# Turning the normalised x of an expert by DMA instead of by TensorE

## The edit

The normalised x of experts 1 to 7 is cut into its high and low f16 part while it still lies in token order (step 13), in a new buffer x_cut. Eight DMA transposes, issued by SyncE, write both parts to one of two xT buffers. Expert 0 keeps its transposes on TensorE. The loops over experts 1 to 6 take two experts in each round, so that the buffer is known when the program is built.

```diff
-        xT = sb("xT2", [P, 2, KT, CH], F16)
+        x_cut = sb("x_cut", [P, 2, TT, D], F16)
+        xT = sb("xT2", [P, 2, 2, KT, CH], F16)
...
-        TURN_AT = {FT - 1: [0, 1], FT: [2, 3]}
+        X_CUT_AT = NORM_AT + 1
...
+            def turn_x(e, buf):
+
+                sp.wait_ge(x_low, e * TT)
+                settle(sp, sp_gate)
+                sp.wait_ge(x_high, e * TT)
+                settle(sp, sp_gate)
+                if later(e - 1):
+                    sp.wait_ge(hidden_ready, (e - 1) * FT)
+                    settle(sp, sp_gate)
+                for part in (HI, LO):
+                    for t in range(TT):
+                        sp.dma_start_transpose(out=xT[:, buf, part, :, t * P:(t + 1) * P], in_=x_cut[:, part, t]
+                                               ).then_inc(x_turned, DMA)
+
+            def expert(e, buf):
+                for k in range(PAIRS):
+                    load_pair(e, k)
+                turn_x(e, buf)
...
+            def x_cut_high(e):
+                if later(e - 1):
+                    act.wait_ge(x_turned, (e - 1) * 2 * TT * DMA)
+                for t in range(TT):
+                    act.wait_ge(normed, e * TT + t + 1)
+                    act.copy(x_cut[:, HI, t], x_norm[:, t]).then_inc(x_high, 1)
...
-                    if more and f in TURN_AT:
-                        for kt in TURN_AT[f]:
-                            turned_high(e + 1, kt)
+                    if more and f == X_CUT_AT:
+                        x_cut_high(e + 1)
...
+            def x_cut_low(e):
+                for t in range(TT):
+                    dve.wait_ge(x_high, (e - 1) * TT + t + 1)
+                    dve.tensor_tensor(x_cut[:, LO, t], x_norm[:, t], x_cut[:, HI, t], ALU.subtract).then_inc(x_low, 1)
...
-            def first(e, f):
+            def first(e, buf, f):
                 if f == 0:
-                    pe.wait_ge(turned_lo, (e + 1) * KT)
+                    if later(e):
+                        pe.wait_ge(x_turned, e * 2 * TT * DMA)
+                    else:
+                        pe.wait_ge(turned_lo, KT)
...
-                    if more and f in TURN_AT:
-                        for kt in TURN_AT[f]:
-                            turn(e + 1, kt)
```

More of the change, by code:

```diff
@@ L1060, in feed_phase @@
         turned, turned_hi, turned_lo = sem("turned2"), sem("turned2_hi"), sem("turned2_lo")
+        x_high, x_low, x_turned = sem("x_high"), sem("x_low"), sem("x_turned")
+        sp_gate = sem("sp_gate")
         hidden_ready = sem("hidden_ready")
@@ L1070, in feed_phase, with in_pairs @@
         STEPS = FT + 2
-        def turn_bank(e, kt):
-            return 6 + kt % 2 if later(e) else kt
+        def in_pairs(eng, step):
+            with eng.Fori(0, E // 2 - 1) as i:
+                step(i * 2 + 1, 1)
+                step(i * 2 + 2, 0)
         PROJECT_AT = {3: 0, 5: 1, 7: 2, 9: 3}
         NORM_AT = 12
-        TURN_AT = {FT - 1: [0, 1], FT: [2, 3]}
+        X_CUT_AT = NORM_AT + 1
         OWN_CUTS = {False: {0: [2], 1: [3], 2: [4, 5], 3: [6, 7]}, True: {1: [PAIRS - 1]}}
@@ L1092, in load_pair @@
                 load_weight_pair(sp, s, io, keep, e, k)
+            def turn_x(e, buf):
[14 more added lines that the diff above has]
+                turn_x(e, buf)
             for k in range(STAGES, PAIRS):
                 load_pair(0, k)
-            with sp.Fori(1, E) as e:
-                for k in range(PAIRS):
-                    load_pair(e, k)
+            expert(1, 1)
+            with sp.Fori(1, E // 2) as i:
+                expert(i * 2, 0)
+                expert(i * 2 + 1, 1)
             for t in range(TT):
@@ L1160, in cut_high, with turned_high @@
                                scale=WEIGHT_SCALE).then_inc(w_high, 1)
-            def turned_high(e, kt):
-                act.wait_ge(turned, e * KT + kt + 1)
-                act.copy(xT[:, HI, kt], ps[:, turn_bank(e, kt)]).then_inc(turned_hi, 1)
+            def turned_high(kt):
+                act.wait_ge(turned, kt + 1)
+                act.copy(xT[:, 0, HI, kt], ps[:, kt]).then_inc(turned_hi, 1)
+            def x_cut_high(e):
[4 more added lines that the diff above has]
+                    act.copy(x_cut[:, HI, t], x_norm[:, t]).then_inc(x_high, 1)
             def frame(e, more):
@@ L1180, in frame @@
                         cut_high(e + 1, CUT_AT[f])
-                    if more and f in TURN_AT:
-                        for kt in TURN_AT[f]:
-                            turned_high(e + 1, kt)
+                    if more and f == X_CUT_AT:
+                        x_cut_high(e + 1)
             cut_high(0, 0)
             for kt in range(KT):
-                turned_high(0, kt)
+                turned_high(kt)
             cut_high(0, 1)
             frame(0, True)
-            with act.Fori(1, E - 1) as e:
-                frame(e, True)
+            in_pairs(act, lambda e, buf: frame(e, True))
             frame(E - 1, False)
@@ L1233, in normalize, with turned_low @@
                                       ALU.subtract, ALU.mult).then_inc(normed, 1)
-            def turned_low(e, kt):
-                dve.wait_ge(turned_hi, e * KT + kt + 1)
-                dve.tensor_tensor(xT[:, LO, kt], ps[:, turn_bank(e, kt)], xT[:, HI, kt], ALU.subtract).then_inc(turned_lo, 1)
+            def turned_low(kt):
+                dve.wait_ge(turned_hi, kt + 1)
+                dve.tensor_tensor(xT[:, 0, LO, kt], ps[:, kt], xT[:, 0, HI, kt], ALU.subtract).then_inc(turned_lo, 1)
+            def x_cut_low(e):
+                for t in range(TT):
+                    dve.wait_ge(x_high, (e - 1) * TT + t + 1)
+                    dve.tensor_tensor(x_cut[:, LO, t], x_norm[:, t], x_cut[:, HI, t], ALU.subtract).then_inc(x_low, 1)
             def add_b2(e):
@@ L1280, in frame @@
                         normalize(e + 1)
-                    if more and f in TURN_AT:
-                        for kt in TURN_AT[f]:
-                            turned_low(e + 1, kt)
+                    if more and f == X_CUT_AT:
+                        x_cut_low(e + 1)
                     if f == 1 and not later(e):
@@ L1296, in _ @@
             for kt in range(KT):
-                turned_low(0, kt)
+                turned_low(kt)
             cut_low(0, 1)
             frame(0, True)
-            with dve.Fori(1, E - 1) as e:
-                frame(e, True)
+            in_pairs(dve, lambda e, buf: frame(e, True))
             frame(E - 1, False)
@@ L1315, in project @@
                         pe.wait_ge(keep["o_first_loaded"], 2 * DMA)
[L1316 to L1319, removed]
+                if later(e) or t >= 2:
                     pe.wait_ge(x_new_done, e * TT + t - 1)
@@ L1325, in project, with turn @@
                 ins.then_inc(projected, 1)
-            def turn(e, kt):
+            def turn(kt):
                 if kt == 0:
[L1329 to L1333, removed]
+                    pe.wait_ge(normed, TT)
                 for t in range(TT):
-                    ins = pe.transpose(ps[:, turn_bank(e, kt), t * P:(t + 1) * P], x_norm[:, t, kt * P:(kt + 1) * P], ident[:])
+                    ins = pe.transpose(ps[:, kt, t * P:(t + 1) * P], x_norm[:, t, kt * P:(kt + 1) * P], ident[:])
                 ins.then_inc(turned, 1)
-            def first(e, f):
+            def first(e, buf, f):
                 if f == 0:
-                    pe.wait_ge(turned_lo, (e + 1) * KT)
+                    if later(e):
+                        pe.wait_ge(x_turned, e * 2 * TT * DMA)
+                    else:
+                        pe.wait_ge(turned_lo, KT)
                 if f % 2 == 0:
@@ L1346, in first @@
                 for n, (kt, a, b) in enumerate(steps):
-                    ins = pe.matmul(ps[:, 4 + f % 2], w1c[:, f // 2, a, kt, (f % 2) * P:(f % 2 + 1) * P], xT[:, b, kt],
+                    ins = pe.matmul(ps[:, 4 + f % 2], w1c[:, f // 2, a, kt, (f % 2) * P:(f % 2 + 1) * P], xT[:, buf, b, kt],
                                     start=(n == 0), stop=(n == len(steps) - 1))
@@ L1362, in second, with frame @@
                     ins.then_inc(slice_used, 1)
-            def frame(e, more):
+            def frame(e, buf, more):
                 for f in range(STEPS):
                     if f < FT:
-                        first(e, f)
+                        first(e, buf, f)
                     if more and f in PROJECT_AT:
                         project(e + 1, PROJECT_AT[f])
-                    if more and f in TURN_AT:
-                        for kt in TURN_AT[f]:
-                            turn(e + 1, kt)
                     if f >= 2:
@@ L1378, in _ @@
             for kt in range(KT):
[L1379 to L1383, removed]
+                turn(kt)
+            frame(0, 0, True)
+            in_pairs(pe, lambda e, buf: frame(e, buf, True))
+            frame(E - 1, (E - 1) % 2, False)
 def build(nc, io):
```

## What the kernel has to compute

```python
x = x + _L0_xattn_ref(_layernorm(x), ctx_1024, ctx_1024, mask_Bx1xSxS2_bf1, w_q, w_k, w_v, w_o, rel_emb)
# _L0_ffn_ref on _layernorm(x); E = 8, T = 512, D = 512, F = 2048
tokens = x.reshape(E, T, D)
h = jnp.einsum('etd,edf->etf', tokens, w1) + b1[:, None, :]
h = jax.nn.gelu(h)
y = jnp.einsum('etf,efd->etd', h, w2) + b2[:, None, :]
# x + y
```

## Baseline

| | |
|---|---|
| time, median of 3 | 2107.98 us (2106.82 to 2109.37) |
| the profiled execution | 2107.98 us, span 2106.4 us |
| PE busy | 2072.5 us, 98% |
| DVE busy | 1477.7 us, 70% |
| ACT busy | 1262.6 us, 60% |
| POOL busy | 257.3 us, 12% |
| DMA, mean over the span | 123 GB/s |

### Profiler output for the unedited kernel

One profiled execution on the slowest core, in us unless ns is written; L12 is line 12 of the kernel. 1 busy time (PEld: TensorE's weight loads), 2 busy tenths in 40 slices (PEclk: granted clock), 3 DMA queues, 4 the chain that ended last, 5 costly groups with the idle time before them and its releaser, 6 DMA issues. The chain is left out here.

```text
span 2106.4 us, 44956 instructions
## 1 busy us (share of the span) xinstructions
PE 2072.5 (98%) x14482; PEld 1164.2 (55%) x14482; DVE 1477.7 (70%) x2467; ACT 1262.6 (60%) x2199; POOL 257.3 (12%) x547
## 2 busy tenths in 40 slices
PE   8999999999999999999999999799999999999999
PEld 5455546666666666666666666444444444444444
DVE  5655538888888888888888888565455555545442
ACT  4333339999999999999999999433233232323221
POOL 1100001211221121121121121100000000000000
PEclk9999999999999999999999999899999999999999
DMA  7766574333333333433433333353333343423200
GB/s 214 201 169 171 142 212 145 109 104 116 117 104 110 123 104 106 124 106 102 128 104 103 124 109 95 131 189 122 128 117 127 117 139 105 160 103 126 80 21 20
DMA packets 261813, 259.41 MB, mean 123 GB/s; under 512 B 152272, under 2 KB 202576, under 8 KB 261712
## 3 DMA queue, kind: packets, MB, share of 16 engines
q1 hardware_dynamic: 241744, 213.62, 32.7%
q0 software_dynamic: 20032, 45.30, 7.1%
HBM read 216.20 MB, written 42.47 MB: 123 GB/s over the span
## 5 line engine op out<-in xcount | busy, mean ns | idle before, releaser
L879 DVE CUSTOM_DVE_ANT_0 biased<-ps_attend,skew 128x1024 f32<-128x1024 f32 x512 | 624.2, 1220 | 117.7 <-PE ps_attend L975 98.0
L916 ACT ACTIVATE probs<-biased,neg_max 128x1024 f32<-128x1024 f32 x512 | 588.1, 1149 | 71.0 <-DVE neg_max L879 53.2
L992 PE MATMUL ps_attend<-exchange,probs 128*128 128x128 f32 x4096 | 553.3, 275 | 4.6 <-ACT probs_T L929 1.1
L992 PEld LDWEIGHTS ps_attend<-exchange,probs 128*128 128x128 f32 x4096 | 472.7, 141 | 138.6 <-ACT probs_T L929 29.7
L1175 ACT ACTIVATE hidden<-ps_feed,b1T 128x512 f32<-128x512 f32 x128 | 88.0, 687 | 506.5 <-PE ps_feed L1347 506.4
L1347 PE MATMUL ps_feed<-xT,w_cut 128*128 128x512 f16 x1536 | 349.8, 379 | 1.4 <-DVE xT L1237 1.4
L1357 PE MATMUL ps_feed<-w_cut,h_cut 128*128 128x512 f16 x1536 | 350.9, 379 | 0.0
L929 ACT COPY probs_T<-ps_attend 128x512 f32<-128x512 f32 x576 | 321.1, 568 | 15.2 <-PE ps_attend L992 15.2
L975 PE MATMUL ps_attend<-k_parts,q_parts 128*128 128x512 f16 x1024 | 310.0, 385 | 4.4 <-issue 3.6
L895 DVE COPY probs_T<-ps_attend 128x512 f32<-128x512 f32 x448 | 304.3, 679 | 1.3 <-PE ps_attend L992 1.2
L955 PE MATMUL ps_attend<-probs_T,v_head 128*32 128x256 f32 x4096 | 273.7, 385 | 0.6 <-DVE o_head L868 0.6
(11 more groups left out here) (92 smaller groups left out, 1554.4 us busy)
## 6 DMA issues: line engine op xcount, KB each, us to landing
weights_in<-in_w SPq DMA_DIRECT2D x128, 512.0 KB, 4.2
skew<-rel_scratch SPq DMA_DIRECT2D x64, 960.0 KB, 4.7
q_parts<-q_scratch SPq DMA_DIRECT2D x128, 128.0 KB, 2.6
k_parts<-k_scratch SPq DMA_DIRECT2D x128, 128.0 KB, 2.8
c_in<-in_ctx SPq DMA_DIRECT2D x8, 1024.0 KB, 6.1
x_in<-in_x POOLq DMA_DIRECT2D x8, 1024.0 KB, 7.9
k_scratch<-qk_cut SPq DMA_DIRECT2D x32, 256.0 KB, 3.2
v_scratch<-v_out SPq DMA_DIRECT2D x32, 256.0 KB, 4.1
```

Of the source, the lines that this page charges most:

```text
L879: dve.tensor_tensor_reduce(out=biased[:, t % 4], in0=ps[:, 2 * (t % 2):2 * (t % 2) + 2].rearrange("p b k -> p (b k)"), in1=skew[:, p, at:a ...
L916: act.activation(probs[:, unit % 4], biased[:, unit % 4], ACT.Exp, bias=neg_max[:, col:col + 1], scale=-1.0, accum_out=row_sum[:, par, uni ...
L992: ins = pe.transpose(bank[:, k * P:(k + 1) * P], probs[:, (t - LAG) % 4, kt * P:(kt + 1) * P], exchange[:])
```

## A guess before measuring

TensorE was taken to bound the feed stage, so removed PE transposes leave the time: 2107.98 - 12.3 = 2095.7 us. Predicted 2096 us, 2093 to 2138 in 8 cases of 10.

## On the chip

The kernel needs nearly the same time, 0.31% less.

| | before | after |
|---|---|---|
| time, median of 12 | 2107.62 us (2105.89 to 2109.37) | 2100.6 us (2098.12 to 2105.79) |
| profiled execution | 2107.98 us, span 2106.4 | 2098.42 us, span 2096.9 |
| PE busy | 2072.5 us | 2059.6 us |

The ratio is 0.9969, 95% interval 0.996 to 0.9978: the kernel became 7.0 us faster. The profiled execution is one of the fastest of its twelve; the runs now spread over 7.7 us, where they spread over 3.5.

The account below looks back on a forecast made before the run.

Parts of the forecast that it names:

- This term of the sum: TensorE, feed stage: two packets of eight transposes leave experts 1 to 7, 1.75 us an expert, 12.3 us in seven.
- The chain with a deadline: From x_norm through casts and subtractions to eight transfers of 128 KB: issuable at about 1530.1, 13.2 us free before next expert.
- The way to a slower kernel: Eight transposes run serially at 2.6 us or worse, 20.8 us; each expert starts 7.6 us late, 2149 us; slower overall 0.35.
- Weight loads that queue behind them on the same queue have several steps of slack: Loads queued behind the transposes: issued long before their cuts, so the delay was given no cost in the sum.

Follow-up runs that it names:

- the run with half the transposes: The changed kernel without the four transposes of x_cut's low part in experts 1 to 7, whose matmuls read the high part instead: 2103.71 us, ratio 0.9983.

## Afterwards

### Why the prediction was right, and what it left out

**The main cause of the 7.0 us.** TensorE no longer issues 112 transposes of experts 1 to 7. They stood in an engine without idle time and cost 1.75 us an expert, 12.3 us in all. With TensorE's experts written out, which removes its jumps back, the changed kernel took 2094.45 us against 2107.52, a gain of 13.1 us. This term of the sum was right. The gain of the change itself is smaller because new idle time came at two jumps back of TensorE's loop, as told below.

**The chain with a deadline.** Predicted was that the transposes can be issued 13.2 us ahead of the next expert and fit. Measured were 13.2 us, 11 us to issue eight transposes, at least 1.22 us each, and 2.5 us from issue to landing. The prediction had no term for the time to issue them. The transposes fit with next to nothing to spare: TensorE waited 0.4 us once in the changed kernel. The way to a slower kernel, transposes one after another at 2.6 us each, did not come about: they overlap, at one in about 1.3 us, which is what SyncE needs to issue one.

**The step that failed: "Weight loads that queue behind them on the same queue have several steps of slack".** For their cuts they have it: held back even longer, they made nothing wait. But the sentence asked only who needs the loads, not whom they disturb, and the prediction gave the loop over pairs (two experts in each round) no price at all. TensorE's pair loop is fetched anew each time round: with that loop alone put into the kernel before, the instruction queue moved 45 packets instead of 23. The transposes keep SyncE busy for 11 us, so that three pairs of weight loads leave together around the jump back, and TensorE waits behind the jump: 1.45 and 2.11 us in the changed kernel, at experts 3 and 5, each 15 matmuls past the jump. The profile names nothing that these waits wait for; that it is the fetch of instructions is concluded from their places: from 1350 us on such waits stand behind the jumps back of the refetched loop and nowhere else. Holding the loads back until three slices into the next expert cut them to 1.0 us and brought the time to 2096.74 us. In a kernel without any transpose, bunching the loads ahead of the jump raised the idle time from 1.1 to 7.5 us and the time from 2099.27 to 2105.96 us. Jumps and traffic together took some 4 to 6 of the 12.3 us; the predicted 2096 us missed the measured 2100.6 by about that. That the time still lay inside the range is in part luck: the range was wide for late transposes, and what cost the time was something else.

The Trainium skill (Runtime: NRT & Kernel Launch, Instruction fetch mechanics) says that a taken branch to code outside the sequencer's window must wait for a DMA fetch, in blocks of 16 KiB. The traces agree with this: the instruction queue's 0.72 MB in 44 packets are 16.4 KB each, in the feed stage such waits stand only at the jumps back of the long loop, and the short loop, with five jumps back, had none. They do not agree with the window of two such blocks of 256 instructions that the section names: the short loop has 448 matmuls and 448 weight loads, and with it the queue moved only 23 packets in the whole run.

**What stays open.** The pair loop put into the kernel before never waited, even with the loads held until 1.7 us ahead of the expert's end. Either that burst came too late, by 0.4 us against the changed kernel's, or the place of the instructions matters too, as the program is longer there by the PE transposes. Something beside traffic does play a part: with the loads held back in the changed kernel, TensorE waited 0.53 us at a jump around which the DMA engines were idle (share 0.01), where the kernel before, with the pair loop, waited not at all at a share of 0.44 to 0.63. The waits stand either at the jump itself or 15 matmuls behind it, which would fit a border between two fetched blocks there; no run moved it. The spread of 7.7 us over the runs of the changed kernel has no explanation either.

### What to carry to other kernels

A transfer put on an in-order queue also moves everything behind it: ask not only whether the delayed transfers are still in time, but what runs while they now burst. When a loop body is doubled to name buffers, look at the instruction queue's packets and for idle time of the kind "issue" a few instructions behind the jump back; write the loop out on the engine that sets the time, or keep large transfers away from the jump.

When an engine is 98% busy and the removed work stands between its matmuls, the distance between starts of neighbouring groups tells the gain: here it gave 12.3 us, where 13.1 were measured with the jumps back removed.

### What the runs showed of the hardware

- A DMA transpose of 128 KB from SBUF to SBUF takes SyncE about 1.27 us to issue, against 0.37 us for a plain load of weights. The 56 of them added 30,464 packets of under 512 bytes (182,736 against 152,272), 544 each.
- Behind a jump back of a loop that is fetched again, among data transfers, TensorE waited up to 4.3 us, although a fetched block is only 16.4 KB. A jump back of the same loop cost 0.5 us with the DMA engines idle around it.
- With TensorE's experts written out, the instruction queue moved 40 packets and TensorE did not wait for any of them, also at expert 3, where the DMA engines were 92% busy.
- After the gap of 4.3 us the granted clock fell to 0.72 of full speed, a mean over five microseconds; for the first two of them it was 0.50, the level of 1.2 GHz. There 36 matmuls took 9.63 us instead of 7.93. A gap of 3.6 us in the run with half the transposes was not followed by this at expert 3 (7.94 us); at expert 5 of that run, behind 3.1 us, the group took 9.46 us. At expert 0, behind the usual wait of 5.7 us, the same kind of group took 7.94 us in some profiled runs and up to 9.95 in others, with the same instructions there: a single profiled span is uncertain by 2 us.
